# Attention scores on 64-row halves of the TensorE array, in quarter units, with the softmax bias on VectorE

### Which function is being tuned?

```python
q = _fq_sym(q, axis=-1)          # scale per token and head
k = _fq_sym(k, axis=-1)
v = _fq_sym(v, axis=2)           # scale per channel
attn = jnp.einsum('bhqd,bhkd->bhqk', q, k)
attn = jax.nn.softmax(attn.astype(jnp.float32), axis=-1)
attn = _fq_unsigned(attn, axis=-1)   # max over keys / 255, rounded to 0..255
out = jnp.einsum('bhqk,bhkd->bhqd', attn, v)
```

### What does the change do?

The transposed queries of two heads now share 128 rows as the keys do, and a score matmul reads 64 rows, those of its head: even heads rows 0 to 63, odd heads rows 64 to 127. As the exp pass runs three units behind the max pass, the two work on heads of opposite parity. TensorE's unit goes in four quarters: a max piece, an exp piece of 512 keys, a post, four value matmuls (for the last head of a tile eight in each of the first two quarters). The bias and the softmax normalisation move from GpSimd to VectorE. Value matmuls run eight units behind the max pass in place of seven, with four cast buffers in place of three. In the set-up, the query copies become one ScalarE copy of all 128 rows for each tile (before: half-height copies by ScalarE and, for odd tiles, one by VectorE), the clearing of the zero rows goes, and a small zero tile serves the clearing of the slot lists in HBM. Some buffers change their place.

The core of the diff:

```diff
-        qT = arena_b[:, 0:Q_END].rearrange("p (t h q) -> p t h q", t=NT, h=H)
+        qT = arena_b[:, Q_START:Q_END].rearrange("p (t c q) -> p t c q", t=NT, c=PAIRS)
...
-            gpsimd.memset(arena_b[:, 0:Q_END], 0.0).then_inc(zeroed, 1)
+            gpsimd.memset(zeros[:], 0.0).then_inc(zeroed, 1)
...
-                if n == 1 + NT // 4:
-                    gpsimd.wait_ge(v_s4, NT // 4)
-                    gpsimd.memset(vTi, 0.0).then_inc(v_gone, 1)
...
-                if m == 0:
-                    scalar.copy(qT[0:64, t, 0:H:2, :], tb[0:64])
-                    scalar.copy(qT[64:P, t, 1:H:2, :], tb[64:P]).then_inc(q_even, 1)
                 else:
-                    scalar.copy(qT[0:64, t, 0:H:2, :], tb[0:64]).then_inc(q_odd, 1)
+                    scalar.copy(qT[:, t], tb).then_inc(turned_s, 1)
...
-        def dve_turn_item(n):
...
-            vector.tensor_copy(qT[64:P, t, 1:H:2, :], tb[64:P]).then_inc(q_odd_v, 1)
...
-        NW, NP, NB, MR = 3, 4, 3, 8
+        NW, NP, NB, MR = 3, 4, 4, 8
...
-        LAG_X, LAG_C, LAG_V = 3, 6, 7
+        LAG_X, LAG_C, LAG_V = 3, 6, 8
...
-        def pe_score(out, u, k0):
+        def pe_score(out, u, m):
             t, h = divmod(u, H)
-            return tensor.matmul(out, qT[:, t, h, :], kT[:, h // 2, k0:k0 + 512], start=True, stop=True)
+            rows_h = slice(h % 2 * 64, h % 2 * 64 + 64)
+            return tensor.matmul(out, qT[rows_h, t, h // 2, :], kT[rows_h, h // 2, m * 512:(m + 1) * 512],
+                                 start=True, stop=True)
...
+        def pe_scores_exp(u, m):
+            j = 2 * u + m // 2
+            if m % 2 == 0 and j >= 2:
+                tensor.wait_ge(s_exp, j - 1)
+            ins = pe_score(bank(3 + 2 * (j % 2) + m % 2), u, m)
+            if m % 2 == 1:
+                ins.then_inc(s_sc, 1)
+
+        def pe_values(v, m):
+            t, h = divmod(v, H)
+            cols = slice(h * HD, (h + 1) * HD)
+            each = NT // 2 if h == H - 1 else NT // 4
+            if m == 0:
+                tensor.wait_ge(s_wide, v + 1)
+                if h == 0 and t > 0:
+                    tensor.wait_ge(n_out, t)
+            for kt in range(m * each, min((m + 1) * each, NT)):
+                ins = tensor.matmul(bank(7)[:, cols], pT[:, v % NB, kt // 2, :, kt % 2], v_int[:, kt, cols],
+                                    start=(kt == 0), stop=(kt == NT - 1))
+                if kt == NT - 1:
+                    ins.then_inc(s_pv, 1)
...
         def pe_attention():
             for i in range(U + LAG_V):
...
+                for m in range(4):
                     if i < U:
+                        pe_scores_max(i, m)
+                    if 0 <= i - LAG_X < U:
+                        pe_scores_exp(i - LAG_X, m)
+                    pe_post(4 * i + m)
+                    if i >= LAG_V:
+                        pe_values(i - LAG_V, m)
...
-                    gpsimd.wait_ge(s_exp, 2 * v + 2)
-                    gpsimd.tensor_tensor(n, psums[:, t, :, 0], psums[:, t, :, 1], ALU.add).then_inc(n_sum, 1)
-                    gpsimd.wait_ge(n_rec, t + 1)
-                    gpsimd.tensor_scalar(n, n, 1e-8, None, ALU.max).then_inc(n_max, 1)
...
-                    gpsimd.wait_ge(s_two, u // 2 + 1)
-                    gpsimd.tensor_tensor(nb_t[:, two], umax[:, two], neg_sq[:, t, h:h + 2], ALU.mult).then_inc(s_neg, 1)
-                    gpsimd.wait_ge(s_neg, u // 2 + 1)
-                    gpsimd.tensor_scalar(nbias[:, two], nb_t[:, two], LN255, None, ALU.add).then_inc(s_bias, 1)
...
+        def dve_bias(u):
+            t, h = divmod(u, H)
+            if u % 2 == 0:
+                if u >= MR:
+                    vector.wait_ge(s_exp, 2 * (u + 1 - MR) + 2)
+                vector.wait_ge(s_two, u // 2 + 1)
+            vector.tensor_scalar(nbias[:, u % MR:u % MR + 1], umax[:, u % MR:u % MR + 1], neg_sq[:, t, h:h + 1], LN255,
+                                 ALU.mult, ALU.add).then_inc(s_bias, 1)
...
+                for m in range(4):
                     if i < U:
+                        dve_max(i, m)
+                    if m == 1 and i % 2 == 0 and 2 <= i <= U:
+                        dve_bias(i - 2)
+                        dve_bias(i - 1)
+                    if last and m == 0:
+                        vector.wait_ge(s_exp, 2 * v + 2)
+                        vector.tensor_tensor(norm[:, t, :], psums[:, t, :, 0], psums[:, t, :, 1], ALU.add).then_inc(n_sum, 1)
+                    elif last and m == 1:
...
+                        vector.reciprocal(norm[:, t, :], norm[:, t, :]).then_inc(n_rec, 1)
+                    elif last and m == 2:
...
+                        vector.tensor_scalar(norm[:, t, :], norm[:, t, :], 1e-8, None, ALU.max).then_inc(n_max, 1)
...
+                    dve_post(4 * i + m)
...
```

More of the change, by code:

```diff
@@ L128, in build @@
         rv = sb("rv", [P, C])
-        vTi = qT[:, NT - 2:NT].rearrange("p t h q -> p t (h q)")
+        vTi = arena_b[:, Q_END - C * T:Q_END].rearrange("p (c t) -> p c t", c=C)
+        zeros = sb("zeros", [P, E * REGION // P])
         def bank(k):
@@ L143, in build @@
         xT_mm, xT_s = sem("xT_mm"), sem("xT_s")
-        v_mm, v_s, v_round, v_mm4, v_s4, v_gone = (sem(n) for n in ("v_mm", "v_s", "v_round", "v_mm4", "v_s4", "v_gone"))
+        v_mm, v_s, v_round, v_mm4, v_s4 = (sem(n) for n in ("v_mm", "v_s", "v_round", "v_mm4", "v_s4"))
         proj, scaled, whole = sem("proj"), sem("scaled"), sem("whole")
         k_full, k_hi, k_rest, k_mid, slots4 = (sem(n) for n in ("k_full", "k_hi", "k_rest", "k_mid", "slots4"))
-        turn4, kT_s, q_even, q_odd, q_odd_v = (sem(n) for n in ("turn4", "kT_s", "q_even", "q_odd", "q_odd_v"))
+        turn4, turned_s = sem("turn4"), sem("turned_s")
         wp_scaled, sq_ready = sem("wp_scaled"), sem("sq_ready")
@@ L222, in pe_turn_item @@
                     tensor.wait_ge(slots4, n + 1)
[L223 to L229, removed]
+                if n > 0:
+                    tensor.wait_ge(turned_s, j - 1)
                 tb = bank(4 + m).bitcast(BF16)
@@ L293, in act_turn_item @@
                 if n < KEYS:
[L294 to L298, removed]
-                if m == 0:
-                    scalar.copy(qT[0:64, t, 0:H:2, :], tb[0:64])
-                    scalar.copy(qT[64:P, t, 1:H:2, :], tb[64:P]).then_inc(q_even, 1)
+                    scalar.copy(kT[:, :, t * P:(t + 1) * P], tb).then_inc(turned_s, 1)
                 else:
-                    scalar.copy(qT[0:64, t, 0:H:2, :], tb[0:64]).then_inc(q_odd, 1)
+                    scalar.copy(qT[:, t], tb).then_inc(turned_s, 1)
         def act_setup():
@@ L451, in build @@
         U = NT * H
-        LAG_X, LAG_C, LAG_V = 3, 6, 7
+        LAG_X, LAG_C, LAG_V = 3, 6, 8
         half_a, half_b = bank(2)[:, 0:D], bank(2)[:, D:2 * D]
         fillers = sem("fillers")
-        s_mm, s_max, s_two, s_neg, s_bias, s_sc, s_exp, s_pv = (
-            sem(n) for n in ("s_mm", "s_max", "s_two", "s_neg", "s_bias", "s_sc", "s_exp", "s_pv"))
+        s_mm, s_max, s_two, s_bias, s_sc, s_exp, s_pv = (
+            sem(n) for n in ("s_mm", "s_max", "s_two", "s_bias", "s_sc", "s_exp", "s_pv"))
         s_turn = ring("s_turn", NP)
@@ L545, in pe_scores_max @@
             if j == 0:
[L546 to L549, removed]
+                tensor.wait_ge(turned_s, 2 * ITEMS)
                 tensor.wait_ge(sq_ready, 1)
@@ L555, in pe_attention @@
         def pe_attention():
             for i in range(U + LAG_V):
-                a, v = i - LAG_X, i - LAG_V
-                for half in range(2):
+                for m in range(4):
                     if i < U:
[L560 to L583, removed]
@@ L608, in act_attention @@
                         if half == 0 and a % 2 == 0:
-                            scalar.wait_ge(s_bias, a // 2 + 1)
+                            scalar.wait_ge(s_bias, a + 2)
                         if half == 0 and a >= NW:
@@ L718, in pool_attention @@
             gpsimd.wait_ge(sq_ready, 1)
+            gpsimd.wait_ge(slots_clear, 16)
             gpsimd.memset(choose[:], SENT)
@@ L721, in pool_attention @@
             for i in range(U + LAG_V):
-                v = i - LAG_V
-                t = v // H
                 pool_post(4 * i)
+                pool_post(4 * i + 1)
                 if 0 <= i - LAG_C < U:
                     pool_widen(i - LAG_C)
-                if v >= 0 and v % H == H - 1:
-                    n = norm[:, t, :]
-                    gpsimd.wait_ge(s_exp, 2 * v + 2)
-                    gpsimd.tensor_tensor(n, psums[:, t, :, 0], psums[:, t, :, 1], ALU.add).then_inc(n_sum, 1)
-                    gpsimd.wait_ge(n_rec, t + 1)
-                    gpsimd.tensor_scalar(n, n, 1e-8, None, ALU.max).then_inc(n_max, 1)
-                pool_post(4 * i + 1)
-                pool_post(4 * i + 2)
[L735 to L740, removed]
-                    gpsimd.wait_ge(s_two, u // 2 + 1)
```

(57 more changed lines are left out.)

19 lines of the change are left out of this document (3 added, 16 removed).

### What did one profiled run look like?

How to read it: one execution, slowest core, us unless ns; L and a number is a source line. 1 busy time by engine, 2 the same in 40 slices (tenths; PEclk the granted TensorE clock), 3 DMA queues, 4 the chain that set the end, 5 groups by cost and what they waited for, 6 DMA issues and landing times. The chain is left out here.

```text
span 1417.7 us, 24071 instructions
## 1 busy us (share of the span) xinstructions
PE 1047.8 (74%) x7908; PEld 587.6 (41%) x7908; DVE 1067.7 (75%) x2375; ACT 810.8 (57%) x1444; POOL 899.2 (63%) x1001
## 2 busy tenths in 40 slices
PE   4978798888876877877678787677775459999810
PEld 2555244444433333433333343333332237888600
DVE  5657899899877887987778798687874459666653
ACT  1446697787765757776476776657675014555200
POOL 8253375575676767667685765867777645555376
PEclk9989799989977989898798998989997569999955
DMA  4000264455433554444343454334544414555344
GB/s 157 0 1 1 45 105 85 91 93 97 92 70 64 79 92 76 90 89 69 75 86 72 81 93 95 68 67 76 89 85 77 149 36 124 164 161 162 104 131 128
DMA packets 306926, 124.83 MB, mean 88 GB/s; under 512 B 278019, under 2 KB 296835, under 8 KB 306548
## 3 DMA queue, kind: packets, MB, share of 16 engines
q1 hardware_dynamic: 296274, 99.94, 34.4%
q0 software_dynamic: 9712, 20.95, 5.8%
q10 hardware_dynamic: 818, 2.39, 0.4%
HBM read 39.16 MB, written 16.96 MB: 40 GB/s over the span
## 5 line engine op out<-in xcount | busy, mean ns | idle before, releaser
L613 ACT ACTIVATE room<-banks,nbias,sq 128x1024 uint8<-128x1024 f32 x512 | 615.3, 1203 | 272.1 <-PE banks L541 266.0
L541 PE MATMUL banks<-arena 128*128 128x512 bf16 x2048 | 615.3, 420 | 156.2 <-DVE hmax L817 149.2
L817 DVE TENSOR_REDUCE hmax<-banks 128x1 f32<-128x512 f32 x1024 | 661.0, 684 | 79.7 <-PE banks L541 71.4
L715 POOL CAST room<-room 128x2048 bf16<-128x2048 uint8 x256 | 478.7, 1893 | 5.7
L541 PEld LDWEIGHTS banks<-arena 128*128 128x128 bf16 x2048 | 172.4, 102 | 421.7 <-DVE hmax L817 317.2
L578 PEld LDWEIGHTS banks<-arena,room 128*128 128x128 bf16 x4096 | 180.5, 100 | 176.5 <-POOL room L715 85.9
L578 PE MATMUL banks<-arena,room 128*128 128x16 bf16 x4096 | 182.3, 171 | 67.1 <-POOL room L715 67.1
L742 POOL TENSOR_TENSOR nb_t<-umax,neg_sq 128x2 f32<-128x2 f32 x128 | 25.0, 195 | 252.8 <-DVE umax L848 190.1
L1193 POOL DMA_INDIRECT room<-x_norm,spare x95 | 93.7, 987 | 69.6 <-PE banks L959 61.7
L1034 ACT ACTIVATE room<-room 128x128 f32<-128x128 f32 x111 | 34.3, 309 | 131.1 <-DVE room L1061 131.1
L979 PE MATMUL banks<-arena,room 128*128 x380 | 100.8, 389 | 0.0
(11 more groups left out here) (242 smaller groups left out, 1072.4 us busy)
## 6 DMA issues: line engine op xcount, KB each, us to landing
arena<-in_experts SPq DMA_DIRECT2D x33, 384.0 KB, 3.9
y_rows<-room SPq DMA_DIRECT2D x95, 128.0 KB
room<-room SPq DMA_TRANSPOSE x256, 3.0
x2T<-in_ctxT ACTq DMA_DIRECT2D x1, 2048.0 KB, 9.8
x_sb<-in_x SPq DMA_DIRECT2D x1, 2048.0 KB, 14.7
x_norm<-xn SPq DMA_DIRECT2D x16, 128.0 KB, 1.7
out_y<-x_sb SPq DMA_DIRECT2D x16, 128.0 KB, 2.5
room<-x_norm,spare POOLq DMA_INDIRECT x95, 3.2
```

What stands on the lines that cost most here:

```text
L541: return tensor.matmul(out, qT[:, t, h, :], kT[:, h // 2, k0:k0 + 512], start=True, stop=True)
L613: scalar.activation(words[:, a % NW, half * (T // 2):(half + 1) * (T // 2)], banks[:, b0:b0 + 2, :].rearrange("p m n -> p (m n)"), ACT.Exp ...
L715: gpsimd.tensor_copy(pT[:, u % NB], bytes_T[:, u % NP]).then_inc(s_wide, 1)
L817: vector.tensor_reduce(hmax[:, u % MR, m:m + 1], bank(j % 2), AX.X, ALU.max).then_inc(s_max, 1)
```

### How fast was the old version?

| what | value |
|---|---|
| median of 3 runs (lowest to highest) | 1422.25 us (1421.16 to 1423.25) |
| the profiled execution: its time, its span | 1418.98 us, 1417.7 us |
| busy, share of the span: PE (TensorE matmul) | 1047.8 us, 74% |
| DVE (VectorE) | 1067.7 us, 75% |
| ACT (ScalarE) | 810.8 us, 57% |
| POOL (GpSimd) | 899.2 us, 63% |
| mean granted TensorE clock (1 is full speed) | 0.87 |

### What was expected?

VectorE was taken to pace the attention, with hiccups. Attention terms -48 + 36 + 10 - 45 - 6 = -53 us and -7 us before it gave -60 us: 1422 to 1362 us, range 1322 to 1418 us.

### What happened to the run time?

New time over old: 1.0436, so slower.

The changed kernel takes 1483.53 us (median; 1482.05 to 1489.5), the kernel before 1422.75 us. The ratio is 1.0436, with a 95% interval of 1.0405 to 1.0468: 61 us slower, where 60 us faster was forecast. The profiled execution has a span of 1483.5 us and a mean granted clock of 0.606, against 0.87 before.

A forecast was written before the change was run, and what follows sets the result against it.

The forecast's parts named there:

- term for the clock: In attention, the forecast read a granted clock of 0.90 over 160 to 1075 us and included no change to it.
- The bound: Through attention VectorE sets the pace, with hiccups: busy 38.98 of 40 us undisturbed, 761.72 of 915 us overall.
- the undisturbed stretch: Attention from 160 to 200 us, read as about 14 heads' units, some 2.86 us of VectorE each.
- The overlap: In attention, max and exp scores on opposite array halves should overlap; part of 45 us off the 68.5 us score wait.
- the strongest way to slower: In attention, TensorE drains between 64-row scores and 128-row values, 3.84 us a unit, about 1455 us; slower given 0.17.
- VectorE's terms: In attention, the moved bias adds 36 us (some 250 small operations) and the moved normalisation steps about 10 us.
- the forecast's 53 us of gain in the attention: The attention's sum: -48 + 36 + 10 - 45 - 6 = -53 us.
- The 47.7 us wait: In attention, VectorE's idle time waiting for GpSimd's normalisation sum; moving the normalisation to VectorE removes all 47.7 us.
- the quarter units: In attention, they spread the value matmuls; part of 45 us off the 68.5 us score wait.
- the saving on TensorE's side: In attention, 45 of VectorE's 68.5 us wait for score matmuls go, and another 6 us of unlisted gaps.
- the freed GpSimd: In attention, casts no longer wait behind the bias on GpSimd; part of 45 us off the 68.5 us score wait.
- The set-up: Before attention, two full ScalarE copies replace three half-height ones, and a VectorE copy and a clearing go: -7 us.

### Why was the prediction wrong?

The main cause: score matmuls on 64 rows left TensorE's granted clock at 0.50 through the attention. With scores back on 128 rows and everything else of the change kept, the clock was 0.90 and the time 1422.08 us; with 64-row scores (and the set-up of the queries that goes with them) as the only change to the kernel before, the clock was 0.50 and the time 1491.13 us. The changed kernel took 1483.53 us.

**The clock was taken as given.** The forecast was 1362 us, and its sum held no term for the clock: it read 0.90 in the attention before and left it there. This is the step that failed. In both kernels the clock had fallen to the lower level just ahead of the attention, where TensorE waited for the last queries (a mean clock of 0.57 and 0.59 from 136 to 160 us). Before, it came back: 1.00 from 160 to 200 us, with TensorE busy 36.93 of 40 us. In the changed kernel it did not: 0.50, with TensorE busy 39.81 of 40 us. The scores are the same numbers in both; before, half of the rows were zero. What kept the clock low is thus how many rows a score matmul uses, not pauses of TensorE and not what is computed.

**What the half clock cost.** From the first to the last exponential the attention grew by 78.7 us. In the stretch without posts (the output projection, layer norm and routing of finished tiles) the pace went from 2.50 to 3.00 us a unit, and TensorE, which takes 0.75 us for each of a unit's four quarters, had no pause left. The clock is not all of these 3.00 us: some 0.9 are switches between 64-row and 128-row matmuls (0.14 us to the values, 0.08 us back, an estimate). With a further 128-row matmul in each quarter the clock was 1.00 from 170 to 210 us; from the rows of that stretch a unit with all its switches would take TensorE some 2.1 us at full clock, less than VectorE's 2.64 with the scores on 128 rows. That is an estimate: no run held 64-row scores at full clock over the whole attention, and how the loss divides between clock and switches was not measured. The fp32 matmuls of the posts slowed as well (403 to 714 ns for the output projection). Taking half of the value matmuls away gave 16 us, moving the bias back to GpSimd 6 us, both 32 us: at half clock TensorE and VectorE are both near their limit, and relief for one alone gave little.

**The bound was read right, the unit was not.** The forecast took VectorE as the pace at full clock, 2.86 us a unit in the undisturbed stretch, from some 14 units in 40 us. The exponentials say 16 units, or 2.50 us. The value matmuls start some units late, so TensorE's count in that stretch was too low a measure. Over the whole attention a unit took 3.63 us before (928.2 us for 256), so posts and waits cost more than the forecast thought.

**The overlap was real, and the strongest way to slower was half right.** The forecast's way to slower, 1455 us, had drains of 0.15 us eight times a unit, no overlap, and full clock; it set a unit of the undisturbed stretch (3.84 us) against the mean pace with posts (3.70 us). The drains were there, eight a unit and some 0.14 and 0.08 us long. But two scores on opposite halves took 0.61 us together, on the same half 1.03 us, and with both passes on the same half the kernel took 1764.52 us. By the estimate above, drains and overlap at full clock would not have made TensorE the bound; the clock was missing from this rival too. The Trainium skill, TensorEngine Tiling (Array Packing), Key Properties, states that tiles run matmuls in parallel and that a change of tiling mode drains the array; the trace agrees with both, with these numbers.

**VectorE's terms.** The bias was forecast at 36 us and cost 38.3 us (204 ns each). The normalisation was forecast at 10 us and cost 14.3 us in the changed kernel; with scores on 128 rows, where VectorE set the pace, it cost 31.5 us, two operations a tile of about 1 us. There VectorE's busy time rose by 64 us in 915 us, and the time was 1422.08 us: so without the overlap, but at full clock, the forecast's 53 us of gain in the attention came to nothing. With 128-row scores and the bias back on GpSimd the kernel took 1382.48 us.

**The 47.7 us wait was not 47.7 us.** Its removal was counted in full. Moved alone, the normalisation gave 1422.62 us against 1422.19 us; TensorE's wait of 50.4 us for casts stood beside it, and is the likely reason. Once values ran eight units behind, the move gave 14 to 15 us: 1384.25 against 1370.60 us with half units, and 1397.46 against 1382.48 us with quarter units.

**The lag was no term of the sum, and the quarter units had the wrong sign.** The forecast put the saving on TensorE's side down to overlap, quarter units and the freed GpSimd. Values eight units behind in place of seven, with a fourth cast buffer, alone took the kernel before to 1384.25 us: the wait of value matmuls for casts fell from 50.4 to 1.9 us. Quarter units with 128-row scores, the bias on GpSimd and the old lag took 1445.05 us, with a wait of 81.0 us. This wait stood in the trace before, among TensorE's waits, and was not read. At the longer lag and with 128-row scores, quarter units cost 12 to 13 us (1382.48 against 1370.60 us, and 1397.46 against 1384.25 us).

**The set-up.** It was forecast at 7 us less; the exponentials started 10.0 us earlier.

### What carries over to other kernels?

Before a matmul is moved to part of the array's rows, put the granted clock into the sum as a term of its own: work the engine's time out at both levels, and try the part-array form alone in the kernel. A one-line lag with one more buffer is worth trying before a reorder: here it gave 2.8% alone (1384.25 us), and 3.7% with the normalisation moved (1370.60 us). A wait on the busiest engine is worth its length only if no other wait stands behind it; try its removal alone.

### What did the runs show of the hardware that was not expected?

- TensorE stayed at half clock through some 1000 us of attention when its scores used 64 of 128 rows, also where it worked without a pause (39.81 of 40 us). That held in two overlapping halves, on one half without overlap, in the old order, and with every second score on 128 rows: a mean of 0.50 each time. With a further 128-row matmul of 256 columns in each quarter it was 0.91 at first and 0.54 over the attention. Rows of zeros in a 128-row matmul did no harm: 0.90 before.
- A switch between 64-row scores and 128-row values cost some 0.14 us one way and 0.08 us the other, at half clock.
- A VectorE operation on very little data can last until a GpSimd cast ends. From the timeline of the kernel before:

```profile
697.85 3.20 DVE L627 TENSOR_TENSOR small<-small 128x1 f32<-128x1 f32 x1
699.14 1.89 POOL L715 CAST room<-room 128x2048 bf16<-128x2048 uint8 x1
```

  The VectorE operation on one element a partition ends at 701.05 us, the cast at 701.03 us; the operation behind it takes 0.16 us. The Trainium skill, GPSIMD Engine Reference, Specifications, states that GpSimd shares SBUF interfaces with VectorE and that VectorE instructions with two SBUF inputs, or in a 2-port mode, contend there. The trace agrees for this operation with two inputs. Of the moved normalisation steps the one with two inputs took 0.43 us on average in the changed kernel and 1.01 us with scores on 128 rows; the one with a single input took 0.59 and 1.09 us, and whether it ran in a 2-port mode is not shown.
